# Counting loop of a four-layer graph network: bank-by-bank waits for the turning, degree products after the second batch, one copy moved between evictions

## The edit

TensorE's wait ahead of the first two batches is split: batch 0 waits for ScalarE's copy of batch 2 of the tile before, batch 1 for that of batch 3. The 25 degree products move from ahead of batch 0 to behind batch 1 (in the last turn behind batch 0) and have a semaphore of their own, for which VectorE waits before L645. ScalarE copies batch 2 after five of its seven evictions and no longer after all seven; batch 3 is still copied at the end.

```diff
             def banks_free(t, b):
 
                 if b == 0:
+                    pe.wait_ge(copied, act_copied_after(t - 1, 2))
+                elif b == 1:
                     pe.wait_ge(copied, act_copied_after(t - 1, 3))
                 else:
                     pe.wait_ge(first_copied, t)
...
-                    if b == 0:
-                        for j in range(TILES):
-                            nc.tensor.matmul(bank(RING, DEGREES + TILES)[:, DEGREES + j:DEGREES + j + 1], block(j), m["one16"], start=True, stop=True, skip_group_check=True)
...
+            def degrees(t):
+                for j in range(TILES):
+                    last = nc.tensor.matmul(bank(RING, DEGREES + TILES)[:, DEGREES + j:DEGREES + j + 1], count16[:, t - 1, j * P:(j + 1) * P], m["one16"], start=True, stop=True, skip_group_check=True)
+                last.then_inc(degree_made, 1)
+
             def tile(t, counts=True):
                 if counts:
 
                     pe.wait_ge(written, t * NGR + NGR)
                     banks_free(t, 0)
                     turn(t, 0)
+                    banks_free(t, 1)
                 turn(t, 1, counts)
+                if counts:
+                    degrees(t)
                 pe.wait_ge(hot_ready, t * 2 + 1)
...
                     for b in range(len(BATCHES)):
-                        if b in (0, 2):
+                        if b < 3:
                             banks_free(TILES, b)
                         turn(TILES, b, True, False)
+                        if b == 0:
+                            degrees(TILES)
...
                         dve.wait_ge(turned, turned_after(t, 0))
+                        dve.wait_ge(degree_made, t)
                         dve.wait_ge(half_stored[0], t * 16)
...
             def tile(t, counts=True):
                 copy_turned(t, 1, counts)
-                for g in range(NGR):
+                for g in range(RING):
                     write(t, g, g % RING, t * NGR + (NGR + g + 2))
                 if counts:
                     copy_turned(t, 2)
+                for g in range(RING, NGR):
+                    write(t, g, g % RING, t * NGR + (NGR + g + 2))
+                if counts:
                     copy_turned(t, 3)
```

More of the change, by code:

```diff
@@ L380, in build_counts @@
     turned, copied, first_copied = nc.alloc_semaphore("batch_turned"), nc.alloc_semaphore("act_batch_copied"), nc.alloc_semaphore("dve_batch_copied")
+    degree_made = nc.alloc_semaphore("tile_degrees_made")
     edges_done, x_loaded, degree_summed = nc.alloc_semaphore("edges_done"), nc.alloc_semaphore("ln0_x_loaded"), nc.alloc_semaphore("out_degrees_summed")
```

## The computation

```python
def _L0_gnn_ref(x, edge_index):
    n = x.shape[0]
    row, col = (edge_index[0], edge_index[1])
    ones = jnp.ones((edge_index.shape[1],), dtype=x.dtype)
    deg_row = jnp.maximum(jax.ops.segment_sum(ones, row, num_segments=n), 1.0)
    deg_col = jnp.maximum(jax.ops.segment_sum(ones, col, num_segments=n), 1.0)
    w = jax.lax.rsqrt(deg_row[row] * deg_col[col])
    def spmm(feat):
        msg = feat[col] * w[:, None]
        return jax.ops.segment_sum(msg, row, num_segments=n)
    h = x
    out = h
    for _ in range(K):
        out = spmm(out) * BETA + h * ALPHA
...
edge_index = jnp.stack([src, dst])
h = jnp.maximum(_layernorm(x, axis=-1), 0.0)
x = x + _L0_gnn_ref(h, edge_index)
...
x = x + _L1_gnn_ref(h, L1_gnn_W, L1_gnn_att_src, L1_gnn_att_dst, L1_gnn_bias, edge_index)
...
x = x + _L2_gnn_ref(h, L2_gnn_qW, L2_gnn_kW, L2_gnn_vW, src, dst)
...
x = x + _L3_gnn_ref(h, edge_index, L3_gnn_W, L3_gnn_b)
```

## The kernel as it stood

| what | value |
|---|---|
| median of three runs | 1600.06 us |
| profiled execution: its own time, its span | 1606.92 us, 1605.1 us |
| counting loop, with its setup and tail | about 84 to 315 us of the span |
| busy over the whole span: PE, DVE, ACT | 78%, 79%, 32% |
| start of L645 in consecutive turns | 204.25, 212.65, 221.01, 229.33, 237.68, 245.94 us |
| the same 16 turns earlier than the last | 111.09 us, so 8.43 us a turn |
| spacing of L645 between 111.09 and 245.94 us | 8.26 to 8.67 us |

### Profiler output for the unedited kernel

The page is one execution under the profiler, slowest core; times in us unless marked ns, Lnnn a source line. Parts: engine busy times, 40 slices in busy tenths (PEclk is TensorE's granted clock), DMA queues, the critical chain, the costliest instruction groups (busy, mean ns, idle before and its releaser), DMA issues. The chain is left out here.

```text
span 1605.1 us, 44909 instructions
## 1 busy us (share of the span) xinstructions
PE 1244.5 (78%) x18543; PEld 1185.8 (74%) x18544; DVE 1260.8 (79%) x2327; ACT 519.1 (32%) x1021; POOL 346.3 (22%) x211
## 2 busy tenths in 40 slices
PE   4757877589899899899898400688884899999378
PEld 4356766489899899899898300677774799999378
DVE  7888888667677577577565899899998799999732
ACT  0047776500000000000000587233333677777310
POOL 1400000000000000000000101488884355556200
PEclk6867777689999999999999655899998899999679
DMA  0012322377766586578540476455553367777393
GB/s 11 0 47 100 110 99 109 117 237 285 270 243 245 221 293 231 220 265 298 194 155 2 145 223 242 165 207 201 192 187 116 115 248 279 278 263 254 122 330 95
DMA packets 88810, 297.51 MB, mean 185 GB/s; under 512 B 22399, under 2 KB 23976, under 8 KB 88604
## 3 DMA queue, kind: packets, MB, share of 16 engines
q1 hardware_dynamic: 66668, 231.86, 40.7%
q10 hardware_dynamic: 21600, 61.45, 9.9%
q0 software_dynamic: 336, 1.20, 0.3%
HBM read 188.31 MB, written 106.16 MB: 183 GB/s over the span
## 5 line engine op out<-in xcount | busy, mean ns | idle before, releaser
L1298 PE MATMUL psum<-work,count 128*128 128x192 f16 x6250 | 527.9, 249 | 39.4 <-issue 39.4
L1298 PEld LDWEIGHTS psum<-work,count 128*128 128x128 f16 x6250 | 525.5, 99 | 41.8 <-issue 40.5
L1639 PE MATMUL psum<-count 128*128 128x98 f16 x625 | 113.2, 209 | 134.5 <-DVE count L1686 98.2
L935 ACT ACTIVATE work<-work 128x1248 f32<-128x1248 f32 (+1 forms) x6 | 7.2, 1203 | 591.7 <-DVE work L918 591.6
L1678 POOL TENSOR_TENSOR count<-count 128x970 bf16<-128x970 f32 (+1 forms) x75 | 166.6, 2235 | 91.4 <-ACT count L1671 91.4
L1904 PE MATMUL psum<-count 128*128 128x100 f16 (+1 forms) x1875 | 176.7, 207 | 10.6 <-DVE count L1988 6.6
L1217 DVE SCALAR_TENSOR_TENSOR work<-psum,small,work 128x96 f32<-128x96 f32 x250 | 79.2, 317 | 133.1 <-PE psum L1298 132.7
L1905 PE MATMUL psum<-count 128*128 128x100 f16 (+1 forms) x1875 | 176.6, 207 | 0.0
L1904 PEld LDWEIGHTS psum<-count 128*128 128x128 f16 x1875 | 162.6, 98 | 14.7 <-DVE count L1988 10.7
L1639 PEld LDWEIGHTS psum<-count 128*128 128x128 f16 x625 | 61.1, 98 | 141.1 <-DVE count L1686 98.3
L1905 PEld LDWEIGHTS psum<-count 128*128 128x128 f16 x1875 | 164.1, 98 | 1.3 <-issue 1.3
(11 more groups left out here) (286 smaller groups left out, 2689.0 us busy)
## 6 DMA issues: line engine op xcount, KB each, us to landing
count<-onehots_by_src SPq DMA_DIRECT2D x75, 800.0 KB, 7.0
count<-bucket_rows_by_dst SPq DMA_DIRECT2D x50, 800.0 KB, 4.3
x<-bucket_rows_by_src SPq DMA_DIRECT2D x75, 400.0 KB, 6.3
onehots_by_src<-x ACTq DMA_DIRECT2D x75, 400.0 KB, 6.1
count_f<-count SPq DMA_DIRECT2D x25, 800.0 KB, 7.6
count<-count_turned SPq DMA_DIRECT2D x25, 800.0 KB, 5.2
count<-count_f SPq DMA_DIRECT2D x17, 800.0 KB, 4.3
count_turned<-x SPq DMA_DIRECT2D x25, 416.0 KB, 2.4
```

Of the source, the lines that this page charges most:

```text
L1298: last = nc.tensor.matmul(bank[i % BANKS], count16[:, j, i * P:(i + 1) * P], y[par][:, j, :], start=(j == 0), stop=(j == TILES - 1))
L1639: nc.tensor.matmul(ps[:, at:at + GW], node_hot[SRC][t % 2][:, s, :], high[:, s, :], start=True, stop=False, skip_group_check=True)
```

## On the chip

Faster: a run takes 1.4% less time than it did.

The changed kernel takes 1578.34 us (median of four runs, 1574.98 to 1583.04) against 1600.13 us before (1594.42 to 1607.03): 21.8 us less, a ratio of 0.9864 with a 95% interval of 0.9817 to 0.9911. The forecast was 1598 us and no change.

The account below looks back on a forecast made before the run. VectorE was taken to bound the kernel, near its floor of 8.35 us a turn. Savings of 1 us (ids) and 2.4 us (degree sum's wait), less 1 us (added wait), gave about 2 us less: 1598 us, range 1591 to 1605.

Parts of the forecast that it names:

- VectorE sets the pace.: In the loop's steady stretch VectorE was taken as the bound: busy 70.44 of 80 us, about 7.4 us of an 8.43 us turn.
- The floor of 8.35 us: VectorE's spacing per turn was held to be already near 8.35 us, so the time would stay.
- The gap of 0.7 us: VectorE's idle time between copying the first batch and taking the ids, at the loop's turn; claimed untouched by the change.
- the waits for the ids: VectorE's listed waits, 10.6 us in 14 turns; only some 1 us in all was claimed to be a true wait.
- ScalarE can start some 0.8 to 1.2 us earlier.: Batch 0 under ScalarE's last copy and degrees behind batch 1 let ScalarE's next copy start 0.8 to 1.2 us earlier.
- One more semaphore wait of VectorE in each turn: The added VectorE wait in each turn was claimed to cost an estimated 1 us in all.
- The way to slower: ScalarE's batch 2 copy delays evictions, turning and degree sum 0.4 us in 24 turns: 1610 us; slower by over 0.5%: 0.11.

## Looking back

### Why the prediction was wrong

The main cause: before the change two engines held each other up once a turn. ScalarE needed 6.04 us for its copies and evictions, then TensorE 2.42 us for degree products, two batches of transposes and the ids before ScalarE could go on, and 6.04 + 2.42 us are the whole turn of 8.455 us. The change takes batch 0 out from behind ScalarE's last copy and the degree products from ahead of its next one. ScalarE's wait falls to 1.2 us (26.2 us in 22 turns), the loop drops under what VectorE needs, and VectorE sets a turn of 7.546 us. Over 21 turns that is 19.1 us of the 21.8 us measured. About a third of it came with a higher TensorE clock (an estimate, worked out in the last section): in turns with the clock at its upper level the split wait alone still saves 0.60 us. With the split wait alone the kernel took 1585.06 us, with the moved degree products alone 1591.10 us, with the moved copy alone 1602.10 us against 1600.73 us: the first two carry the gain, the third nothing.

**"VectorE sets the pace."** This step failed. VectorE had the highest share (70.44 of 80 us busy), and that was taken for the bound. But 12% of its time was idle, and the closed loop could be read from the same table of waits: ScalarE waiting for TensorE in every turn (50.8 us in 21), TensorE waiting for ScalarE in every turn (33.9 us in 21). The Trainium skill, in "Perfetto Trace Analysis", section "Identifying the Most-Contended Engine", names the engine of highest occupancy as the most contended one. Between 120 and 260 us that rule points at VectorE (121.88 us busy, against 101.31 of ScalarE and 98.53 of TensorE's weight loads) and the trace disagrees: the turn was the sum of shares of two less busy engines, and with TensorE's wait split and VectorE untouched the turn went from 8.455 to 7.760 us.

**The floor of 8.35 us.** The prediction took two idle times of VectorE as untouched by the change, 0.7 us between the copy of the first batch and the taking of the ids and 0.33 us ahead of the ids' rows (L596), and so held the turn to be near its floor. This is the step that made the number wrong. (Nor is 8.35 the sum of its terms: 7.4 + 0.7 + 0.33 are 8.43, the whole turn, and one of the spacings before the change was already 8.26 us.) The gap of 0.7 us was read as a fixed cost of the turn of the loop, as its releaser was "issue" even where the ids had long been there. The reading that it was no wait for the ids was right: in the changed kernel, one more wait that is met only at the end of VectorE's own one-hots brought the gap back (0.82 us, and 1609.12 us in all), while the same wait met two one-hots earlier left 1580.87 us. But it was not fixed either. The overhead of a turn starts when the wait ahead of the degree sum is met; if that comes early, it passes while VectorE still works on the one-hots. Before, batch 0 ended at about 212.45 us (seven of thirteen transposes of the 0.89 us from 211.97, an estimate), the degree sum began at 212.65 and the ids were taken at 214.06. The turn before that tells the same with the ids late: batch 0 ended at about 204.10, the ids were turned only at 205.04, and they were taken at 205.71, again 1.6 us after batch 0. So the waits for the ids, 10.6 us in 14 turns, were hardly true waits, as the prediction had it, but they too went with the moment of batch 0 and were not part of a floor. After, the degrees ended 1.18 us ahead of the degree sum, and there was no gap. So VectorE's own floor was 7.4 us, not 8.35: 15 of the 21 turns take 7.36 to 7.43 us.

**"ScalarE can start some 0.8 to 1.2 us earlier."** Right: its wait went from 2.42 to 1.19 us a turn, 1.23 us less. The mechanism of the change was seen and sized, and then left out of the sum, since it was held to lie off the path.

**One more semaphore wait of VectorE in each turn, put at 1 us in all.** No run shows it, and the estimate was worked out from no row: with a second additional wait of VectorE, met early, the changed kernel had a turn of 7.524 us, no more than the 7.546 us without it.

**The way to slower**, that ScalarE's copy of batch 2 would come to wait for TensorE, did not happen: in the changed kernel no such wait is listed, and with the old order of ScalarE put back the turn was 7.486 us, not clearly other.

### What to carry to other kernels

Before a stretch is put down to its busiest engine, look for two engines that wait for each other in every turn and add up their work between those waits; if the sum is the turn, that loop sets the pace, and what stands serially in it is what pays. A gap named "issue" is not a fixed cost: if it stands behind an instruction that waits for another engine, ask when that wait was met, and whether an earlier one would let the overhead pass under work already in hand. A product that only one slow reader needs belongs behind the batch that a whole chain needs.

### What the runs showed of the hardware

From the moment the last wait ahead of the degree sum is met, VectorE takes about 1.6 us or more to the taking of the ids, the first instruction of the next turn; if the wait is met early, that time passes under the one-hots. With a wait for VectorE's own last one-hots added to the changed kernel it was 1.77 us, in the kernel before about 1.6 us. The changed kernel shows both cases by itself, two turns in a row (timeline):

```profile
223.31 0.82 PE L497 MATMUL psum<-small,count 128*128 128x1 f16 x25
...
224.53 0.18 DVE L656 TENSOR_TENSOR x<-x,psum 128x25 f32<-128x25 f32 x1
224.62 0.62 DVE L657 COPY x<-psum 128x896 f16<-128x896 f16 x1
225.77 0.26 DVE L628 TENSOR_SCALAR x<-psum 128x100 f16<-128x100 f32 x1 [0.53 <-issue]
...
230.74 0.78 PE L497 MATMUL psum<-small,count 128*128 128x1 f16 x25
...
232.71 0.18 DVE L656 TENSOR_TENSOR x<-x,psum 128x25 f32<-128x25 f32 x1
232.81 0.62 DVE L657 COPY x<-psum 128x896 f16<-128x896 f16 x1
...
233.34 0.25 DVE L628 TENSOR_SCALAR x<-psum 128x100 f16<-128x100 f32 x1
```

Where the degrees end at 224.13, 0.40 us ahead of the degree sum, the ids are taken 1.64 us later with 0.53 us of gap; where they end at 231.52, 1.19 us ahead, there is none. The Trainium skill, in "Perfetto Trace Analysis", section "Identifying Dependency Chains", says that an instruction that waits for several engines may have additional wait instructions put ahead of it; section "Sequencer-only Instruction (DRAIN, etc)" says of an instruction that the sequencer handles alone that the next one is fetched only after its semaphores are there. The gaps agree with that in kind, though no run shows of which kind VectorE's waits are; which part of the 1.6 to 1.8 us is branch, register load or decoding was not measured.

In five of the 21 turns of the changed kernel the gap comes back, in one of them too short to be listed, and these take 7.8 to 8.2 us in place of 7.4. The trace shows why: in these five turns, and in no other, the 13 transposes of batches 0 and 1 take 1.19 to 1.54 us in place of 0.89 to 0.99, so that the degree products end only 0.40 to 0.79 us ahead of the degree sum; the ids are taken 1.63 or 1.64 us after they end in all five. TensorE's granted clock was 0.50 from 221.6 to 223.1 us, in the turn with the gap shown above, and 1.00 from 229.75 to 230.6, in the one without.

The mean granted clock of TensorE was the higher the shorter the turn in four kernels: 0.74 between 120 and 260 us before, 0.87 after, 0.93 with ScalarE's old order put back, 0.68 with VectorE's wait met late. Two turns of the kernel before, at a granted clock of 0.50 (203.2 to 205.1 us) and 1.00 (211.9 to 213.1 us), show what the clock costs the loop (timeline, other lines left out):

```profile
203.27 1.55 PE L490 MATMUL psum<-small,count 128*128 128x128 f16 x13
...
205.16 0.80 ACT L739 COPY x<-psum 128x768 f16<-128x768 f16 x1 [2.69 <-PE psum L492]
...
211.97 0.89 PE L490 MATMUL psum<-small,count 128*128 128x128 f16 x13
...
213.14 0.80 ACT L739 COPY x<-psum 128x768 f16<-128x768 f16 x1 [1.94 <-PE psum L492]
```

ScalarE's copy of batch 1 starts 8.72 us after that of the turn before in the first case and 7.98 us in the second: 6.03 and 6.04 us of ScalarE, and its wait for TensorE. Over the kernel before this spacing is 7.97 to 8.03 us where the transposes take 0.89 us, and 8.70 to 8.75 us where they take 1.54 or 1.55. With the split wait alone it is 7.38 or 7.39 us and 8.10 to 8.16 us, so at either level of the clock the split wait saves about 0.60 us a turn. In the changed kernel most turns take 7.4 us at the upper level, which is 0.6 us under the 7.98 us before; so of the 0.91 us a turn some 0.6 us come from the order of the work and some 0.3 us from fewer turns at the lower level. That is an estimate: no run holds the clock fixed.
